# Moving and thinning the unread products of constants in a causal attention kernel

### What is the reference?

```python
scores = jnp.einsum('bhqd,bhkd->bhqk', q, k) / jnp.sqrt(jnp.float32(dk))
p_ = jax.nn.softmax(jnp.where(mask, scores, -1e+32), axis=-1) * mask
distcum = jnp.cumsum(p_, axis=-1)
disttotal = p_.sum(-1, keepdims=True)
dist = jnp.sqrt(jnp.clip((disttotal - distcum) * pos, 0.0))
total_effect = jnp.clip(jnp.exp(dist * gamma), 1e-05, 100000.0)
scores = jnp.where(mask, scores * total_effect, -1e+32)
p = jax.nn.softmax(scores, axis=-1)
out = jnp.einsum('bhqk,bhkd->bhqd', p, v)
```

### Which lines change?

Each unit now has one product of constants in place of one per tile: none stands in front of a unit's second tile. For units with u % 4 == 2 it stays ahead of the first tile's transposes. For all others it is made at the start of the step, ahead of the second scores, and the wait for `exp2` that frees its buffer moves there with it.

```diff
+        def pe_constants(pe, k):
+
+            pe.matmul(tp[k % 2][:].rearrange("p (a b) -> p a b", a=4), identb[:], identb[:].unsqueeze(1).to_broadcast([P, 4, P]), start=True, stop=True)
+
         def pe_transposes(pe, m, before, u):
 
             pe.wait_ge(sem("shifted"), m.n * NU + u + 1)
@@ -736,7 +740,8 @@
                 _, j0, n = TILES[k]
                 if not first(m) or k > 1:
                     pe.wait_ge(sem("exp2"), m.n * NT + k - 1)
-                pe.matmul(tp[k % 2][:].rearrange("p (a b) -> p a b", a=4), identb[:], identb[:].unsqueeze(1).to_broadcast([P, 4, P]), start=True, stop=True)
+                if j0 == 0 and u % 4 == 2:
+                    pe_constants(pe, k)
                 for i in range(n):
                     last = pe.transpose(tp[k % 2][:, i * P:(i + 1) * P], span(m, u, (j0 + i) * P, (j0 + i + 1) * P), ident[:])
                 last.then_inc(sem("transposed"), 1)
@@ -751,10 +756,15 @@
                     tail(pe, s)
                 if PER * i + c == 0 and s == 11:
                     pe.wait_ge(sem("op_cleared"), 1)
+                m, u = at(i, c, s, SUM)
+                if m and u % 4 != 2:
+                    k = tiles_of(u)[0]
+                    if not first(m) or k > 1:
+                        pe.wait_ge(sem("exp2"), m.n * NT + k - 1)
+                    pe_constants(pe, k)
                 back, v = at(i, c, s, SCORES2)
                 if back:
                     pe_back(pe, back, v)
-                m, u = at(i, c, s, SUM)
                 before, _ = at(i, c, s, SUM + NU)
                 if m:
                     pe_transposes(pe, m, before, u)
```

### What does the profiler show before the change?

How to read it: one execution, slowest core, us unless ns; L and a number is a source line. 1 busy time by engine, 2 the same in 40 slices (tenths; PEclk the granted TensorE clock), 3 DMA queues, 4 the chain that set the end, 5 groups by cost and what they waited for, 6 DMA issues and landing times. The chain is left out here.

```text
span 3859.0 us, 85051 instructions
## 1 busy us (share of the span) xinstructions
PE 3387.7 (88%) x31424; PEld 1781.2 (46%) x31424; DVE 3427.8 (89%) x5924; ACT 3158.8 (82%) x4921; POOL 2672.9 (69%) x2616
## 2 busy tenths in 40 slices
PE   6888868889888889888889898988888988987898
PEld 2333324454445444444445444454445444554443
DVE  5677689999999999999999999999999999996676
ACT  1222259999999999999999999999999999997344
POOL 0111148888888888888888888888888888886000
PEclk9999979999999999999999999999999999999899
DMA  3222210000000000000000000000000000000121
GB/s 101 71 66 59 62 37 17 17 17 17 17 17 17 18 19 18 19 17 18 17 17 17 17 17 17 17 17 17 17 17 17 19 18 17 19 18 9 47 51 35
DMA packets 222299, 102.10 MB, mean 26 GB/s; under 512 B 174528, under 2 KB 191296, under 8 KB 221376
## 3 DMA queue, kind: packets, MB, share of 16 engines
q1 hardware_dynamic: 221888, 96.67, 10.3%
HBM read 66.22 MB, written 30.41 MB: 25 GB/s over the span
## 5 line engine op out<-in xcount | busy, mean ns | idle before, releaser
L875 POOL TENSOR_TENSOR xe<-xe,far 128x1024 f32<-128x1024 f32 (+15 forms) x1024 | 1321.6, 1291 | 321.3 <-DVE xe L850 302.7
L850 DVE TENSOR_TENSOR_SCAN xe<-wide,zero 128x1024 f32<-128x1024 f32 (+15 forms) x1024 | 1310.3, 1280 | 3.5 <-issue 0.2
L687 PE MATMUL wide<-ks,qs 96*64 96x512 bf16 (+7 forms) x6144 | 850.0, 338 | 317.2 <-DVE xe L850 138.0
L805 ACT ACTIVATE wide<-wide,negmax 128x1024 f32<-128x1024 f32 (+15 forms) x1024 | 769.4, 751 | 63.8 <-DVE negmax L841 58.2
L841 DVE TENSOR_REDUCE negmax<-wide 128x1 f32<-128x1024 f32 (+15 forms) x1024 | 735.7, 718 | 91.1 <-PE wide L689 86.7
L866 POOL TENSOR_SCALAR xe<-xe,max 128x1024 f32<-128x1024 f32 (+15 forms) x1024 | 737.3, 720 | 71.0 <-DVE max L822 70.6
L800 ACT ACTIVATE xe<-xe,rtot 128x1025 f32<-128x1025 f32 (+15 forms) x1024 | 753.4, 833 | 0.0
L822 DVE CUSTOM_DVE_ANT_0 xe<-xe,wide 128x1024 f32<-128x1024 f32 (+15 forms) x1024 | 725.2, 708 | 19.3 <-issue 4.0
L714 PE MATMUL bank<-pt,vals 128*18 128x128 f32 x9216 | 642.7, 284 | 0.2
L794 ACT ACTIVATE xe<-xe 128x1090 f32<-128x1090 f32 x512 | 604.9, 1181 | 0.0
L780 ACT ACTIVATE xe<-xe 128x1090 f32<-128x1090 f32 x512 | 600.6, 1173 | 0.0
(11 more groups left out here) (161 smaller groups left out, 3552.9 us busy)
## 6 DMA issues: line engine op xcount, KB each, us to landing
qs<-qk_parts SPq DMA_DIRECT2D x384, 48.0 KB
ks<-qk_parts SPq DMA_DIRECT2D x384, 48.0 KB
qk_parts<-part SPq DMA_DIRECT2D x96, 128.0 KB, 2.4
xe<-in_xT SPq DMA_DIRECT2D x32, 256.0 KB, 3.9
value_rows<-va SPq DMA_DIRECT2D x64, 72.0 KB, 1.7
vals<-value_rows SPq DMA_DIRECT2D x64, 72.0 KB, 1.8
attended_rows<-o SPq DMA_DIRECT2D x128, 36.0 KB
os<-attended_rows SPq DMA_DIRECT2D x32, 144.0 KB, 3.0
```

The lines of the kernel that those rows point to most:

```text
L687: pe.matmul(dst[g * R:(g + 1) * R, lo:hi], qs[m.p][g][:, q:q + R], ks[m.p][g][:, lo:hi], start=True, stop=hi < w)
L805: act.activation(s1[u % 2][:, 0:WIDTH[u]], s1[u % 2][:, 0:WIDTH[u]], ACT.Exp, bias=negmax[:, m.p, u:u + 1]).then_inc(sem("exp1"), 1)
L850: dve.tensor_tensor_scan(behind(m, u)[:, ::-1], s1[u % 2][:, 0:WIDTH[u]][:, ::-1], zero[:, 0:1].to_broadcast([P, WIDTH[u]]), 0.0, ALU.add, ...
L875: pool.tensor_tensor(span(m, u), span(m, u), far[:, m.s, T - WIDTH[u]:T], ALU.mult).then_inc(sem("far"), 1)
```

### What were the times without the change?

| | |
|---|---|
| time, median of 3 (range) | 3864.97 us (3864.83 to 3872.72) |
| profiled execution: time, span | 3860.85 us, 3859.0 us |
| mean granted TensorE clock | 0.964 |
| busy: PE, DVE, ACT, POOL | 88%, 89%, 82%, 69% |
| PE, DVE, ACT busy in 1000 to 1300 us (attention) | 268.9, 287.4, 290.3 us |

### What was expected?

The prediction took VectorE to set the pace in the attention stage, with idle time from falls of TensorE's clock. It summed 3865 - 32 + 13 = 3846 us, 8 times in 10 between 3785 and 3920.

### What happened to the run time?

New time over old: 1.0131, so slower.

The changed kernel takes 3916.65 us (median of 6 executions, 3902.62 to 3929.86) against 3865.3 us before: ratio 1.0131, 95% interval 1.0108 to 1.0154. It is slower by 1.3%, where 0.5% faster was forecast; the time lies within the range, near its upper end. The profiled execution took 3917.44 us, span 3915.6 us, mean granted clock 0.944 (before 0.964).

A forecast was written before the change was run, and what follows sets the result against it.

The forecast's parts named there:

- -32 and +13: First scores 0.5 us sooner in 64 groups, -32 us; second scores delayed in odd units, 64 x 0.2 = +13 us.
- VectorE sets the pace, and waits for TensorE's first scores where the clock falls: Attention stage: VectorE's row-maximum reduction idles 86.7 us in all for TensorE's first scores, 1.43 us at a clock fall.
- the slow stretch: Some 3 us in most of the 64 groups when TensorE runs at half clock; the second tile's product there takes 0.61 us.
- The place where the clock falls stays: The fall follows the row folding, and the unit behind it (u % 4 == 2) keeps its product, so the fall stays.
- The halving: Odd units' second scores: half of one TensorE delay of up to 0.4 us per group reaches VectorE, 64 x 0.2 = 13 us.
- The strongest way to a slower kernel: TensorE idles more, the clock falls in a second place per group: 64 waits of about 1.4 us, about 3935 us; slower 0.37.

### Why was the forecast wrong?

The main cause of the slower kernel is the product of odd units in front of the second scores. Moving odd units alone, with the 16 products per group of the change, made the kernel 1.1% slower than before (3902.57 us); moving only the units whose buffer is free in time gave 0.2% less than before (3855.69 us), and moving none 3860.46 us. Between moving odd units alone and moving none lie 1.3% (ratios 1.0114 and 0.9982), as much as the whole loss. In one step of each group the moved product waits for ScalarE to read its buffer although VectorE has already freed the scores. TensorE stands idle there for 0.61 us, scores, transposes and row folding all come later (the folding 0.41 us), and VectorE waits 0.30 us for the folded rows. In a group without a fall of the clock the move of the odd units costs 0.44 us (45.52 us with nothing moved, 45.96 us with odd units alone moved), 28 us over 64 groups.

The second part is the clock. TensorE ran at half clock for 317 us instead of 171, and falls cost 1.82 us a group instead of 1.21, 39 us over 64 groups. That this is a price of the clock was shown by making each moved product twice: same order, same waits, 768 products more, half-clock time 116 us, and 3862.37 us instead of 3916.65. Having 16 products in a group instead of 24 is only a part of it: with none moved, falls cost 1.44 us a group, 15 of the 39 us.

What the removal gave back is small: a group without a fall took 45.52 us instead of 45.73, 13 us over 64 groups. So -13 + 28 + 39 = 54 us, where 51 us was measured. By itself the removal is about neutral (3860.46 us, ratio 0.9982, interval 0.9961 to 1.0002); in the order of the change it costs 0.5% (ratio 1.0131 against 1.0079 with the second tiles' products put back). The forecast had summed -32 and +13 and held the time at half clock to stay, so its sum came out with the wrong sign. That the time still lies within the stated range, 3785 to 3920 us, is no support for the sum.

Point by point:

- "VectorE sets the pace, and waits for TensorE's first scores where the clock falls": right. A group with a fall took 47.21 us before, one without 45.73.
- "The removed products are off the path but for one in the slow stretch, whose removal brings the first scores 0.5 us sooner, 32 us in all": mis-sized. A group with one fall costs 1.34 us over one without when only the removal is made (46.86 against 45.52), against 1.48 before: 0.14 us less, not 0.5. Nearly all stretches at half clock last 3.4 us before (48 of 49) and with the removal alone (60 of 64), so a product taken out of one may let other work move in from behind (this is read from the equal lengths and was not tried by itself). The 0.21 us saved in groups without a fall was not in the sum.
- "The place where the clock falls stays": right for the old place, and the step that failed is what was made of it, that the time at half clock would stay. Most falls still begin within some 2 us of the group's first scan, but ten now last three times as long or longer, and others came in places that had few or none before (5 at about 24 and 8 at 35 to 37 us into a group). With the removal alone the half-clock time was 239 us, with removal and move 317 us.
- "Behind the product that waits for ScalarE TensorE arrives up to 0.4 us later, of which 0.2 us per group reaches VectorE, 13 us": the mechanism was right, and the step in which it appears too; TensorE's folding came 0.41 us later there. The halving is the term that was mis-sized: nearly all of the delay reached VectorE, and an earlier odd unit added to it. With odd units alone moved its copy of the folded rows started 0.45 us later than with nothing moved (0.08 us of it from the earlier unit), and the group took 0.44 us more, 28 us in all.
- The strongest way to a slower kernel had been named as a second place of falls in each group, 3935 us. That is the clock's half of what happened; instead of 64 new falls there were 21 more stretches at half clock and ten long ones, and with the wait added that was enough for 3917 us.

Left open is by what the odd units' moved products lower the clock. That they do is on record beyond the one profiled execution: with 16 products each, all executions with odd units' products moved have mean clocks of 0.938 to 0.949, those with none or only u % 4 == 0 moved 0.949 to 0.961. How the price of falls divides (1.82 us a group with all moved, 1.54 with odd units alone, 1.44 with none, 1.13 with u % 4 == 0 alone) is read from one execution each and not safe to that precision.

### What carries over to other kernels?

Filler work belongs where its engine waits anyway and where nothing that the filler itself needs can be late: ask for each place which wait the filler brings along, since the real work behind it inherits that wait, as the scores did here. When work that keeps a clock up is thinned, judge it by groups with and without a fall apart: the full-clock group shows what the order costs, the rest what the clock costs, and a mean hides that they go opposite ways. Two halves of a change are to be run alone and together before the whole is called good or bad; here thinning was harmless alone and cost 0.5% together with the move, and of the move only the odd units' part did damage.

### What did the runs show of the hardware?

TensorE stayed at half clock while, by the profile, it had matmuls throughout. Windows of the changed kernel (length, busy PE, PEld, DVE, ACT, POOL, clock, DMA):

```profile
2524.70:2531.50 6.80, 6.20 (x61) 3.40 (x61) 6.68 (x13) 6.80 (x11) 5.11 (x7) 1.00 0.00 0
2531.50:2534.90 3.40, 3.03 (x18) 1.63 (x19) 3.40 (x6) 2.75 (x5) 2.93 (x4) 0.50 0.02 5
2534.90:2538.30 3.40, 3.40 (x20) 1.32 (x19) 1.40 (x4) 1.77 (x3) 2.72 (x2) 0.50 0.00 0
2538.30:2541.70 3.40, 3.40 (x25) 1.54 (x24) 2.93 (x7) 3.36 (x5) 1.93 (x3) 0.50 0.00 0
2541.70:2545.10 3.40, 3.40 (x39) 1.64 (x37) 3.15 (x7) 2.86 (x6) 3.03 (x3) 1.00 0.01 2
```

The clock fell after a stretch in which TensorE was busy 6.20 of 6.80 us, and came back only after 10.2 us, though TensorE shows no idle time from 2534.9 us on; VectorE, busy 1.40 of 3.40 us in the middle, paid for it. Between 620 and 3500 us of the changed kernel 58 stretches at half clock last 3.4 us, nine 10.2 us and one 20.5 us; with odd units alone moved ten last 6.8 us. The granted clock is 1.00 or 0.50 and nothing between. The page "TensorE: Matmul & The Clock Gate" of the Trainium skill, section "What's actually happening", states just these two levels; the trace agrees.

The same page, section "HAM oscillation — how this bites in real kernels", describes falls brought by waits for DMA of some 3 to 5 us. In this kernel falls came without any such wait: 37 of 48 before and 56 of 68 after the change had no idle gap of TensorE over 0.44 us in the 5 us ahead of them, and none had one over 1.4 us. So a timeline without a long gap was no sign that the clock would hold. The more unread products a group had, the less time was spent at half clock: 116 us with 28, 171 and 181 with 24, 202 to 317 with 16; among those with 16 it depended on where the products stood.
